# Reordering the weight merges at the start of a fused convolution block on eight cores

## The edit

Raw second weights (post, po, ffn2; 1 MB) are loaded ahead of xw and x of tile 1. On TensorE, z of tile 0 goes ahead of the second part of b1, one of the five zero products goes behind z of tile 0, P is computed behind the product with pi of tile 0, half of w2 ahead of the product with pi of tile 1, z of tile 2 is no longer halved, and b_out goes ahead of w1 of tile 0. P uses a bank of t1 in place of one of f1, b_out a bank of f1 in place of one of out. The rounding copy of pi moves from VectorE to ScalarE, and the orders of both engines follow.

```diff
--- before.py
+++ after.py
@@ -34,7 +34,7 @@
 BANK = 512
 assert sum(TILE_ROWS) == H and ROWS == GROUPS * GROUP and NPX <= BANK
 assert all(r % GROUPS == 0 for r in TILE_ROWS)
-WARM_UP = 5
+WARM_UP, FILL = 4, 1
 FF_LAG, LAST_LAG = 4, 5
 
 UNITS = [(t,) for t in range(TILES)]
@@ -162,12 +162,12 @@
         z_ps, t1_ps, f1_ps = banks("z_ps"), banks("t1_ps"), banks("f1_ps")
         out_ps2 = ctx.enter_context(nc.psum_tensor("out_ps", [128, 2, BANK], f32))
         out_ps = [out_ps2[:, c, :] for c in range(2)]
-        b_out_ps = out_ps[0][:, 0:2 * KC]
+        b_out_ps = f1_ps[1][:, 0:2 * KC]
 
         def b1_part(q):
             return t1_ps[1][:, q * 2 * KE:(q + 1) * 2 * KE]
 
-        p_ps = f1_ps[1][:, :]
+        p_ps = t1_ps[0][:, :]
 
         def t1_bank(t, c):
 
@@ -285,10 +285,10 @@
             load_xw(0)
             load_pi()
             load_x(0)
+            load_raw2()
             load_xw(1)
             load_x(1)
             load_xw(2)
-            load_raw2()
             load_x(2)
             load_xw(3)
             load_x(3)
@@ -360,6 +360,7 @@
                     pe.wait_ge(pi_split, 2)
                 if t == 1:
                     pe.wait_ge(b1_taken, 2)
+                    pe.wait_ge(p_copied, 1)
                 for c in range(KC):
                     if t > 1:
                         wait_for(pe, t1_taken, t - 1, 2 * KC, 2 * c + 2)
@@ -377,7 +378,7 @@
                     return
                 if t == 0 and first == 0:
                     pe.wait_ge(b1_taken, 2)
-                    pe.wait_ge(p_copied, 1)
+                    pe.wait_ge(b_out_taken, 1)
                 wait_for(pe, g1_h_done, t, 1, 1)
                 wait_for(pe, g1_l_done, t, 1, 1)
                 for c in range(first, last):
@@ -408,7 +409,7 @@
 
             def make_b_out():
                 pe.wait_ge(p_copied, 1)
-                pe.wait_ge(w2_split, 1)
+                pe.wait_ge(t1_taken, 2 * KC)
                 for o in range(KC):
                     for i, (w, b) in enumerate(((r_p, "ffn2_b"), (r_post, "po_b"))):
                         for q in range(KC):
@@ -450,7 +451,6 @@
 
             def make_p(k):
                 pe.wait_ge(raw2_loaded, 16)
-                pe.wait_ge(t1_taken, 2 * KC)
                 for q in range(KC):
                     last = mm(p_ps[:, k * C:(k + 1) * C], r_po[:, q, k * 128:(k + 1) * 128], r_post[:, q, :],
                                   start=(q == 0), stop=(q == KC - 1))
@@ -468,28 +468,31 @@
                 last.then_inc(w2_made, 1)
 
 
+            def keep_warm(n):
+                for _ in range(n):
+                    mm(t1_ps[0][:, 0:256], zeros[:, 0:128], zeros[:, 0:256], start=True, stop=True)
+
             pe.wait_ge(zeros_set, 1)
-            for _ in range(WARM_UP):
-                mm(t1_ps[0][:, 0:256], zeros[:, 0:128], zeros[:, 0:256], start=True, stop=True)
+            keep_warm(WARM_UP)
             make_w1(0)
             make_b1(0)
             make_w1(1)
+            z_stage(0)
+            keep_warm(FILL)
             make_b1(1)
-            z_stage(0)
-            z_stage(1)
             t1_stage(0)
-            z_stage(2, 0, 1)
-            t1_stage(1)
             make_p(0)
             make_p(1)
-            z_stage(2, 1, 2)
+            z_stage(1)
             make_w2(0)
+            t1_stage(1)
+            z_stage(2)
             make_w2(1)
+            make_b_out()
             z_stage(3, 0, 1)
             w1_stage(0, 0, 3)
             z_stage(3, 1, 2)
             w1_stage(0, 3, KE)
-            make_b_out()
             t1_stage(2)
             z_stage(4)
             t1_stage(3)
@@ -609,6 +612,10 @@
                 act.wait_ge(w1_made, k + 1)
                 activation(w1_hl[0][:, k, :], out_ps2[:, k, :], ACT.Copy).then_inc(w1_copied, 1)
 
+            def copy_pi():
+                act.wait_ge(pi_loaded, 16)
+                activation(pi_hl[0][:, :, :], r_pi, ACT.Copy).then_inc(pi_split, 1)
+
             def copy_p():
                 act.wait_ge(p_made, 2)
                 activation(r_p[:, :, :].rearrange("p k n -> p (k n)"), p_ps, ACT.Copy).then_inc(p_copied, 1)
@@ -632,19 +639,20 @@
             bn_root()
             copy_w1(0)
             copy_w1(1)
+            copy_pi()
             affine(0)
             res_high(0)
+            take_t1(0)
+            copy_p()
             affine(1)
             res_high(1)
-            take_t1(0)
+            copy_w2(0)
+            copy_post()
             take_t1(1)
-            copy_p()
             affine(2)
-            copy_post()
+            copy_w2(1)
             gelu1(0)
-            copy_w2(0)
             res_high(2)
-            copy_w2(1)
             gelu2(0, 0)
             affine(3)
             affine(4)
@@ -722,7 +730,6 @@
 
             def split_pi():
                 dve.wait_ge(pi_loaded, 16)
-                copy(pi_hl[0][:, :, :], r_pi[:, :, :]).then_inc(pi_split, 1)
                 dve.wait_ge(pi_split, 1)
                 tt(pi_hl[1][:, :, :], r_pi[:, :, :], pi_hl[0][:, :, :].bitcast(f32), ALU.subtract) \
                     .then_inc(pi_split, 1)
@@ -827,22 +834,24 @@
             split_w1(0)
             split_w1(1)
             split_pi()
-            take_b1()
             res2(0)
             res_low(0)
+            take_b1()
+            taps(0, 0, 2)
             res2(1)
             res_low(1)
-            taps(0, 0, 8)
+            taps(0, 2, 5)
+            split_w2(0)
+            taps(0, 5, 8)
             res2(2)
+            take_b_out()
             split_g1(0)
-            split_w2(0)
+            split_w2(1)
             res_low(2)
-            split_w2(1)
             taps(1, 0, 2)
             split_post()
             taps(1, 2, 3)
             res2(3)
-            take_b_out()
             taps(1, 3, 4)
             res_low(3)
             taps(1, 4, 5)
```

## What the kernel has to compute

```python
inv = rsqrt(bn_var + 1e-5)
h = (x - bn_mean) * (bn_gamma * inv) + bn_beta        # x: (8, 256, 80, 80) f32
h = irfft2(rfft2(h) * (alpha_real + 1j * alpha_imag)) # per channel
res2 = h
t = conv1x1(h, pi_w, pi_b)                            # 256 -> 256
y = gelu(dwconv3(t, dw_w, dw_b))                      # depthwise 3x3
y = conv1x1(y, fpw_w, fpw_b)                          # 256 -> 256
y = gelu(conv1x1(y, ffn1_w, ffn1_b))                  # 256 -> 512
y = conv1x1(y, ffn2_w, ffn2_b)                        # 512 -> 256
h = conv1x1(y, po_w, po_b) + res2
out = conv1x1(h, post_w, post_b) + x
```

## The kernel as it stood

| | before |
|---|---|
| time, 3 executions | 261.45, 262.44, 290.68 us; median 262.44 |
| profiled execution: its own time / span | 262.17 us / 260.4 us |
| busy share of the span | TensorE 98%, weight load 86%, VectorE 85%, ScalarE 68%, GpSimd 6% |
| chain that ended last | TensorE 98% |
| spans of the eight cores | 258.1 to 260.4 us |

### Its profile

How to read it: one execution, slowest core, us unless ns; L and a number is a source line. 1 busy time by engine, 2 the same in 40 slices (tenths; PEclk the granted TensorE clock), 3 DMA queues, 4 the chain that set the end, 5 groups by cost and what they waited for, 6 DMA issues and landing times.

```text
span 260.4 us, 3629 instructions; the slowest of 8 cores (258.1 to 260.4 us)
## 1 busy us (share of the span) xinstructions
PE 255.3 (98%) x1306; PEld 224.6 (86%) x1306; DVE 221.9 (85%) x341; ACT 176.3 (68%) x260; POOL 16.1 (6%) x21
## 2 busy tenths in 40 slices
PE   7989999999999999999999999999999999999995
PEld 5789999998888988888889888888898888888895
DVE  2467999999999999979799799797996999978332
ACT  4357998879649677597595785976857575656450
POOL 1000000002100100101001001010010010101000
PEclk9959999999999999999999999999999999999999
DMA  6999453221657363480762614106024042244421
GB/s 142 286 337 303 161 155 116 45 83 14 158 121 190 50 147 115 76 202 32 151 160 43 158 51 79 76 0 150 3 37 114 0 78 77 48 117 111 127 105 50
DMA packets 14520, 29.07 MB, mean 112 GB/s; under 512 B 1167, under 2 KB 12295, under 8 KB 14375
## 3 DMA queue, kind: packets, MB, share of 16 engines
q1 hardware_dynamic: 10960, 22.97, 29.5%
q0 software_dynamic: 3264, 5.74, 13.6%
q10 hardware_dynamic: 279, 0.14, 0.2%
HBM read 22.29 MB, written 6.55 MB: 111 GB/s over the span
## 4 chain that ended last, share of the span: by engine, by line
PE 98%; DVE 0%; issue 0%; POOL 0%; POOLq 0%
PE out_ps L330 40%; PE f_ps L330 28%; PE t_ps L330 13%; PE z_ps L350 10%; PE t_ps L473 2%; PE out_ps L438 2%; PE out_ps L465 1%; PE f_ps L455 1%; PE out_ps L415 1%; PE t_ps L446 1%; DVE x_sb L752 0%; DVE xres_sb L814 0%; POOL t_sb L901 0%; POOLq L966 0%
## 5 line engine op out<-in xcount | busy, mean ns | idle before, releaser
L789 DVE SCALAR_TENSOR_TENSOR acc_sb<-t_sb,vecs,acc_sb 128x480 f32<-128x480 f32 (+1 forms) x224 | 139.8, 691 | 1.4 <-ACT acc_sb L565 1.4
L591 ACT ACTIVATE g_sb<-f_ps,b 128x480 f32<-128x480 f32 (+1 forms) x56 | 35.7, 639 | 37.3 <-PE f_ps L330 37.2
L803 DVE TENSOR_TENSOR g_l<-g_sb,g_h 128x960 fp32r<-128x960 f32 (+1 forms) x28 | 31.1, 1110 | 18.2 <-ACT g_h L595 18.2
L330 PE MATMUL f_ps<-g_h,w_h 128*128 128x480 f32 (+1 forms) x112 | 42.3, 378 | 0.2 <-issue 0.2
L330 PE MATMUL f_ps<-g_h,w_l 128*128 128x480 f32 (+1 forms) x112 | 41.4, 370 | 0.0
L330 PE MATMUL out_ps<-g_l,w_h 128*128 128x480 f32 (+1 forms) x112 | 41.4, 369 | 0.0
L330 PE MATMUL out_ps<-g_h,w_l 128*128 128x480 f32 (+1 forms) x112 | 41.3, 369 | 0.0
L330 PE MATMUL f_ps<-g_l,w_h 128*128 128x480 f32 (+1 forms) x112 | 41.3, 369 | 0.0
L330 PE MATMUL out_ps<-g_h,w_h 128*128 128x480 f32 (+1 forms) x112 | 41.2, 368 | 0.0
L350 PEld LDWEIGHTS z_ps<-toep_sb,xw_sb 120*128 120x128 f32 (+1 forms) x224 | 28.8, 201 | 1.6 <-DMA xw_sb<-in_xw 0.9
L350 PE MATMUL z_ps<-toep_sb,xw_sb 120*128 120x120 f32 (+1 forms) x224 | 29.4, 286 | 0.7 <-DVE x_sb L752 0.7
(11 more groups left out here) (78 smaller groups left out, 354.2 us busy)
## 6 DMA issues: line engine op xcount, KB each, us to landing
xw_sb<-in_xw SPq DMA_DIRECT2D x12, 512.0 KB, 6.4
x_sb<-in_x SPq DMA_DIRECT2D x12, 480.0 KB, 7.3
out<-xres_sb SPq DMA_DIRECT2D x12, 480.0 KB, 3.1
xres_sb<-in_x POOLq DMA_DIRECT2D x11, 480.0 KB, 6.0
t_sb<-in_raw_w SPq DMA_DIRECT2D x1, 1024.0 KB, 12.5
xw_sb<-in_xw SPq DMA_DIRECT2D x2, 320.0 KB, 6.3
x_sb<-in_x SPq DMA_DIRECT2D x2, 320.0 KB, 7.1
g_sb<-in_raw_w SPq DMA_DIRECT2D x2, 256.0 KB, 3.9
```

What stands on the lines that cost most here:

```text
L330: ins = mm(dst, stat[i][a], mov[i][b], start=(first and i == 0 and p == 0), stop=(last and i == n - 1 and p == len(PASSES) - 1))
L591: activation(g2_sb[:, c, 0:npx(t)], f1_ps[c % 2][:, 0:npx(t)], ACT.Gelu, bias=b1[:, c:c + 1]).then_inc(gelu2_done, 1)
L789: stt(a, t1_rows(tiles, k, dh, dw), tap_w(dh, dw, k), a, ALU.mult, ALU.add) \
L803: tt(g2_l[:, two, 0:npx(t)], g2_sb[:, two, 0:npx(t)], g2_h[:, two, 0:npx(t)].bitcast(f32), ALU.subtract).then_inc(g2_l_done, 1)
```

## Forecast, written ahead of the run

TensorE was taken to bound the kernel. Of at most 3.8 us (2.0 + 1.1 + 0.7) at the start, minus about 2.3, 1.5 us were to be gained, from 262.4 to 260.9 us, range 258.6 to 263.0.

## Timing with the edit

New time over old: 1.0076, so slower.

The changed kernel takes 264.64 us (median of 7 runs, 262.85 to 264.93) against 262.26 us before: ratio 1.0076, 95% interval 1.0059 to 1.0093, so it is 2.0 us slower by the ratio and 2.4 us by the medians.

What follows compares the result with a forecast made beforehand.

Steps and rivals of the forecast that it cites:

- Step 1: TensorE, busy 98% of the span, bounds the kernel; only a gain at the start counts, moving the end one for one.
- Step 2: Low clock at z of tile 1 and tile 0's pi product: loss shrinks, 3.8 minus about 2.3 makes 1.5 us gained.
- Step 3: Behind b1, TensorE idles about 0.8 us, as the product with pi of tile 0 waits for inputs until near 14.6 us.
- Step 4: Tile 1 lands about 3 us later; P fills most; tile 1's pi product may wait 0.5 to 1 us.
- The way to the other side: Near the start, tile 1 lands later than computed, TensorE waits 2 to 3 us, low clock stays: 264.5 us.

## Review

### Why the prediction was wrong

The prediction was 260.9 us, 1.5 us faster than before, with a range of 258.6 to 263.0; measured were 264.6 us, 0.76% slower. Its chance for a change within 2% was right, its direction and range were not.

**The main cause.** In the first 50 us the new order of merges and loads makes the engines wait for each other longer, and the low clock, which was to shrink, stayed and cost more. With this order alone, the front part undone, the kernel took 266.7 us, 4.4 us more than before. From 22 us on VectorE has no slack in the kernel before (busy 27.98 of 28.03 us), so what it waits longer it does not make up. On the slowest core it idles 6.85 us between the first split of w1 and z of tile 5, against 3.21 us before. It starts 0.87 us earlier and has about 0.3 us less to do, so z of tile 5 starts 2.5 us later (52.62 against 50.10 us), and 210.3 us follow in both kernels. The waits in the 6.85 us are: 0.70 us for the affine of tile 0, which gives most of the earlier start back; 1.73 and 0.93 us for the evacuated product with pi of tile 0, since two taps of tile 0 now stand ahead of tile 1's work; 1.45 us for the affine of tile 1, which ScalarE does behind P's copy, and P runs at the low clock; 0.18 and 0.28 us for b_out and the gelu; and 1.58 us for the rounding of tile 3, behind w1 of tile 0, which runs at the low clock. The last is the slowest core's alone, 0.15 to 0.17 us on the seven others. On core 3, at full clock in both profiles, VectorE idles 3.12 us against 1.25, and z of tile 5 starts 1.3 us later. That these waits are what the order costs is read from the traces; no run took one of them away without making another.

**Step 1: "TensorE bounds this kernel ... From tile 2 on, nothing is changed, so a gain can only come from the start, and it then moves the end one for one".** This is the step that failed, together with the clock in step 2. That the difference arises at the start, and that nothing changed behind z of tile 5, held. But the change reaches beyond tile 1: z of tile 2 is no longer halved, b_out stands ahead of w1 of tile 0, and the orders of ScalarE and VectorE change up to tile 3. The sum put TensorE's waits behind the product with pi of tile 1 at nothing. On every core there were three, 0.45 us ahead of w1 of tile 0, 0.73 to 0.84 us ahead of the product with pi of tile 3 and 0.25 us ahead of z of tile 5, each for VectorE; the slowest core had none of them before. They come because VectorE is full as well: from 22.07 to 50.10 us of the kernel before TensorE was busy 28.03 us and VectorE 27.98 us of 28.03, and the page's 98% and 85% are averages over 260 us that hide it. The Trainium skill, "Perfetto Trace Analysis", section "Identifying the Most-Contended Engine", has the engine with the highest occupancy optimized first, but for TensorE has the headroom judged by the share of the weight loads, beside the FLOPs reached, and not by that of the matmuls. In this case's profile that measure has the two engines level over the whole span already: weight loads 86%, VectorE 85%.

**Step 2: "the clock loss to shrink ... 3.8 minus about 2.3 makes 1.5 us gained".** The clock loss did not shrink. Before, the slowest core had a mean clock of 0.985, after 0.987. The half-clock stretch left z of tile 1 and came to the product with pi of tile 0 (2.77 us, about 1.9 at full clock) and to P, which took 2.69 us where it took 1.73 us at full clock. On the slowest core a second stretch lay over w1 of tile 0 (12 products in 3.43 us in place of 2.01). By these rows the low clock cost TensorE about 3.3 us ahead of z of tile 5 (0.9 + 1.0 + 1.4), against 3.1 us before (2.0 + 1.1), and its waits there came to 3.0 us (1.44 + 0.45 + 0.84 + 0.26) against 0.74 us. These sums, about 2.4 us apart, are the 2.5 us lost, told from TensorE's side.

What the low clock costs in the end changed as well. Over all executions a core at 0.985 to 0.987 was 1.9 us longer than one at full clock before (260.4 against 258.5 us), and 3.1 us longer after (262.8 against 259.7 us). Before, cores at full clock waited 0.2 to 0.5 us for res2 and 0.4 us for the gelu's low half near 28 us, and the cores at 0.985 did not, so a part of the loss was absorbed; in the changed kernel every core has the three waits of step 1, whatever its clock. With the front part alone the clock loss did shrink as forecast: no core fell below 0.992 in five executions, and the kernel took 261.2 us. The merges and loads brought it back: without the front part some core was at 0.981 in each of four executions.

**Step 3: "TensorE still idles about 0.8 us behind b1".** It was 0.66 to 1.44 us. This step held on most cores. The product with pi of tile 0 could start at 13.84 to 14.41 us, near the 14.6 us forecast. The Trainium skill, "TensorE: Matmul & The Clock Gate", section "What's actually happening", says that the array's clock is gated down after idling and released by activity. The profile agrees as far as it goes: the granted clock fell from 1.00 to 0.50 around or behind this wait and the one-column products ahead of it, on seven cores. Core 3 waited 0.84 us there and stayed at 1.000, so the wait alone does not decide it.

**Step 4: "P fills most of that, but the product with pi for tile 1 ... may wait 0.5 to 1 us".** P and half of w2 did fill TensorE, and the product with pi of tile 1 waited 0.01 us. The price was VectorE's, and was not in the sum. That tile 1 lands about 3 us later was right: 19.1 us with z of tile 1 put ahead of P in the changed kernel, against 16.2 us with the front part alone, on the slowest core of each.

**The way to the other side, 264.5 us.** The measured 264.6 us are its number, but only half its mechanism: the low clock stayed, while TensorE never waited 2 to 3 us for tile 1. The waits came further behind, so the agreement is luck.

**What each part is worth.** With the front part alone (z of tile 0 ahead of half of b1, the moved zero product, the copy of pi on ScalarE) the kernel took 261.2 us, 0.38% faster than before. At full clock it is no faster (258.5 us both), so its gain is that the low clock came less. With the merges and loads alone it took 266.7 us, 1.7% slower. So the change is a gain of 1.1 us and a loss of 3.5 us beside it by the medians (3.0 us by the ratios). Inside the loss no single edit is to blame as far as runs show: b_out put back gave 265.1 us; z of tile 1 ahead of P 265.5 us; z and xw of tile 1 ahead of all 265.5 us; x of tile 1 landing early besides, with the elementwise engines in their old order for it, 264.1 us. The affine of tile 4 moved behind the second gelu of tile 0, and besides the first gelu ahead of w2's copy, left the ratio where it was (1.0094 and 1.0109). The old order of P and w2 with b_out early and the raw weights one place earlier took 266.3 us, slower than the change itself. In each a wait of VectorE or TensorE was exchanged for another. The new order of loads was not run by itself. Which order of P and w2 would keep VectorE fed stays open; the best that ran is the old one, behind the front part.

### What to carry to other kernels

Ask of the stretch in which a change acts, not of the whole span, which engines are full there: subtract each engine's idle time in that stretch before and after, and if a second engine has none, fill it first. Here, filling TensorE's waits with weight merges paid nothing, since the elementwise work then ran late and TensorE waited for it further behind. When a change has parts that do not need each other, time them apart: here a gain of 1.1 us was buried under a loss of 3.5 us. And where the clock differs by core, compare cores of equal clock over several executions: that tells a gain in clock from a gain in work.

### What the runs showed of the hardware that was not expected

The same low clock costs more in one kernel than in the other: 1.9 us for a mean clock of 0.985 to 0.987 before, 3.1 us for 0.987 after, against cores at full clock of the same kernel. So of the 2.4 us between the medians about 1.2 us are there at full clock, and about as much is the dearer low clock.

Which cores have a low stretch changes from run to run of one kernel. Of the seven runs of the changed kernel, five had at least one core at 0.987 and took 264.3 to 264.9 us, and the two without took 262.85 and 263.10 us. The wait ahead of the product with pi of tile 0 does not tell a core that falls from one that does not: 0.66 us on a core that fell to 0.50, 0.84 us on one that stayed at 1.00, in the same execution.
